# A fused adaLN, token-routing, mixture-of-experts and FP4 kernel on one core: half of six tiles' expert sums on ScalarE and GpSimd, the front norms applied by ScalarE, Silu for the last three FFN units, and new instruction orders

## The diff under test

1. For experts 1, 3, 5 and 7 of the first three chunks, VectorE's `acc` is replaced by two steps: `wg` on ScalarE multiplies `down`'s PSUM result by the gate into one of two buffers and frees the PSUM bank, and `ag` on GpSimd adds that buffer to `acc`. VectorE's next `acc` waits for `ag`.
2. The two norms ahead of the projection and of the experts: VectorE computed `(x - mean) * rstd` per tile; now it computes only the shift `-mean * rstd` of a group, and ScalarE applies scale and shift (`n1c`, `n2c`).
3. In units 5, 6 and 7 ScalarE computes Silu at once instead of Tanh, and VectorE multiplies once instead of twice (`hh`).
4. `FAR_NORM` is empty, so the units' own norms stay on VectorE and the steps `fn` and `fm` do not occur.
5. The four orders are new. `spare` matmuls go from 66 to 34. On ScalarE the exponentials `expc.1`, `expl.1` and `expc.2` now stand next to each other. Chunk 4's `gelu` steps now have Silu steps (`gact.5.0`, `gact.5.1`) between them where they had Tanh steps.
6. The output buffer `yo` is laid over `n1T`.

```diff
+BY_SILU = (5, 6, 7)
+FAR_NORM = ()
+FAR_SUM = tuple((c, e) for c in (0, 1, 2) for e in (1, 3, 5, 7))
...
 ACT_ORDER (before, parts)
-expc.1.0 ... expl.1.0 gelu.0.14 ... expc.2.0 fqm.1.0 gelu.1.4-5 ... expl.2.0 hqm.0.0 gtanh.1.0
-gelu.4.0 gtanh.5.0 gelu.4.1 hqT.2.0 gelu.4.2 hqm.4.1 gelu.4.3 gtanh.5.1 gelu.4.4 fqm.6.0 gelu.4.5
-hqT.3.0 gelu.4.6-7 hqm.5.0 h2T.6.0 hqT.4.0 gtanh.6.0 fqm.7.0 hqT.4.1 h2T.7.0 hqm.6.0 gtanh.7.0
 ACT_ORDER (after, parts)
+gelu.0.13 expc.1.0 expl.1.0 expc.2.0 wg.0.5 gelu.0.14-15 ... expl.2.0 gelu.1.11-13
+gelu.4.0 gact.5.0 gelu.4.1 hqT.2.0 gelu.4.2-3 gact.5.1 hqm.4.1 gelu.4.4-5 fqm.6.0 hqT.3.0 gelu.4.6-7
+h2T.6.0 hqm.5.0 hqT.4.0 gact.6.0 hqT.4.1 fqm.7.0 h2T.7.0 hqm.6.0 hqT.5.0 gact.7.0
...
 POOL (GpSimd)
+                elif kind == "ag":
+                    _, first, tiles = CHUNKS[a]
+                    j = N_AG[(kind, a, i)] - 1
+                    pool.wait_ge(down_done, MOE[(a, i)] + 1)
+                    nc.gpsimd.tensor_tensor(acc[:, first:first + tiles, :], acc[:, first:first + tiles, :],
+                                            weigh[:, j % 2, 0:tiles, :], ALU.add).then_inc(summed, 1)
...
 ACT (ScalarE)
+                elif kind in ("n1c", "n2c"):
+                    ...
+                    act.wait_ge(shift_ready, N_SHIFT[(kind[0:2] + "B", a, 0)])
+                    for t in range(nb):
+                        src = hp[:, b0 + t, 0, 0:D] if kind == "n1c" else acc[:, b0 + t, :]
+                        last = A.activation(xh[:, k % 2, t, :], src, ACT.Identity, scale=rstd[:, n, t:t + 1],
+                                            bias=shift[:, n, t:t + 1])
+                    last.then_inc(xh_ready, 1)
...
+                elif kind == "wg":
+                    _, first, tiles = CHUNKS[a]
+                    j = N_WG[(kind, a, i)] - 1
+                    act.wait_ge(down_full, MOE[(a, i)] + 1)
+                    if j >= 2:
+                        act.wait_ge(summed, j - 1)
+                    for t in range(tiles):
+                        last = A.activation(weigh[:, j % 2, t, :], down_ps[:, t, :], ACT.Copy,
+                                            scale=gate[:, first + t, i:i + 1])
+                    last.then_inc(down_done, 1)
...
+                    if a in BY_SILU:
+                        A.activation(gth[:, j % 2, :], aux("gu", a, i, 0)[:, 0:I], ACT.Silu
+                                     ).then_inc(aux_taken("gu", a, i, 0), 1)
...
 DVE (VectorE)
-                for t in range(GROUPS[a][1]):
-                    last = V.tensor_scalar(xh[:, k % 2, t, :], src(t), mv[:, n, t, 0:1], rstd[:, n, t:t + 1],
-                                           ALU.subtract, ALU.mult)
-                last.then_inc(xh_ready, 1)
+                V.scalar_tensor_tensor(shift[:, n, 0:w], mv[:, n, 0:w, 0], -1.0, rstd[:, n, 0:w], ALU.mult, ALU.mult
+                                       ).then_inc(shift_ready, 1)
...
+                    if (a, i - 1) in FAR_SUM:
+                        dve.wait_ge(summed, N_AG[("ag", a, i - 1)])
...
+                    if a not in BY_SILU:
+                        dve.wait_ge(gth_ready, N_TANH_G[("gact", a, i)])
+                        V.scalar_tensor_tensor(dst, src, 1.0, aux("gu", a, i, 0)[:, 0:I], ALU.add, ALU.mult
+                                               ).then_inc(aux_taken("gu", a, i, 0), 1)
+                        src = dst
...
+                    V.tensor_tensor(dst, src, aux("gu", a, i, 1)[:, 0:I], ALU.mult).then_inc(aux_taken("gu", a, i, 1), 1)
```

More of the change, by code:

```diff
@@ L60 @@
 PE_ORDER = """
[L61 to L65, removed]
@@ L76 @@
-dn.2.0 down.4.4 up.4.6 down.4.5 up.4.7 down.4.6 dn.3.0 down.4.7 h2T.6.0 hqT.4.0 gu.6.0 hqT.4.1 dn.4.0
-spare.10.12 h2T.7.0 dn.4.1 gu.7.0 hqT.5.0 hqT.6.0 spare.2.13 dn.5.0 spare.4.14 dn.6.0 hqT.7.0 spare.3.15 dn.7.0
+mod.0.0 modh.0.1 modh.0.0 spare.9.0 wT.0.0 hT.0.0 spare.2.1 hr.0.0 mod.0.1 srow.0.0 scol.0.0 wM.0.0 spare.8.2
+place.0.0 hT.1.0 hr.1.0 perm.0.0 srow.1.0 perm.0.1 scol.1.0 spare.5.3 n1.0.0 mix.0.0 inproj.0.3 inproj.0.0-2
+place.1.0 hT.2.0-1 attn.0.0 hr.2.0 perm.1.0 srow.2.0 perm.1.1 n2.0.0 n1.1.0 logits.0.0 inproj.1.0 up.0.0 scol.2.0
@@ new lines @@
+inproj.1.1 up.0.1 mix.1.0 up.0.2 inproj.1.3 gateT.0.0 up.0.3 inproj.1.2 down.0.0 bias2.0.0 down.0.1 up.0.4-5
+attn.1.0 down.0.2-3 up.0.6 place.2.0 down.0.4 up.0.7-8 n2.1.0 perm.2.0 down.0.5 perm.2.1 logits.1.0 down.0.6-7
+up.0.9 soft.0.0 up.0.10 down.0.8 up.0.11 down.0.9 n1.2.0 up.0.12-13 inproj.2.0 down.0.10 up.0.14 down.0.11 perm.2.2
+up.0.15 inproj.2.2 down.0.12-13 up.1.0-1 inproj.2.1 down.0.14-15 wqT.0.0 mix.2.0 perm.2.3 gateT.1.0 inproj.2.3
+h2T.0.0 wqT.0.1 down.1.0 soft.1.0 bias2.1.0 up.1.2-3 attn.2.0 down.1.1 up.1.4 gu.0.0 up.1.5 down.1.2-3 up.1.6
@@ new lines @@
+h2T.1.0 up.1.7-8 down.1.4-5 up.1.9 n2.2.0 down.1.6-7 gu.0.1 logits.2.0 up.1.10 down.1.8 up.1.11 gu.1.0 wqT.0.2
+down.1.9 up.1.12 h2T.2.0 up.1.13 down.1.10-11 up.1.14-15 down.1.12-13 gateT.2.0 up.2.0 down.1.14-15 up.2.1-2 gu.1.1
+down.2.0 up.2.3 bias2.2.0 up.2.4-5 down.2.1 gu.2.0 up.2.6 down.2.2-3 gu.2.1 up.2.7 down.2.4 soft.2.0 down.2.5
+up.2.8-9 down.2.6 up.2.10 down.2.7 h2T.3.0 up.2.11 down.2.8-9 up.2.12-13 down.2.10-11 hqT.0.0 up.2.14 down.2.12
+up.2.15 down.2.13 gu.3.0 down.2.14 up.3.0 down.2.15 up.3.1 gu.3.1 h2T.4.0 down.3.0 dn.0.0 up.3.2 down.3.1 up.3.3-4
@@ L78 @@
+down.3.2 up.3.5 gu.4.0 hqT.1.0 down.3.3 gu.4.1 down.3.4 gu.4.2 up.3.6 down.3.5 gu.4.3 up.3.7 down.3.6 dn.1.0 h2T.5.0
+down.3.7 up.4.0 gu.5.0 up.4.1 down.4.0 gu.5.1 up.4.2 hqT.2.0 down.4.1 up.4.3 dn.2.0 up.4.4 down.4.2-3 up.4.5 hqT.3.0
+down.4.4 up.4.6 down.4.5 up.4.7 h2T.6.0 down.4.6 dn.3.0 down.4.7 hqT.4.0 gu.6.0 dn.4.0 hqT.4.1 spare.2.4 dn.4.1
+spare.3.5 h2T.7.0 hqT.5.0 gu.7.0 spare.2.6 hqT.6.0 dn.5.0 spare.3.7 dn.6.0 hqT.7.0 dn.7.0
 """
 DVE_ORDER = """
-silu.0.0 lnA.0.0 mod.0.0 lnB.0.0 lnC.0.0 lnA.2.0 wbc.0.0 lnA.1.0 lnB.1.0 scol.0.0 wM.0.0 rank.0.0 lnC.1.0 pl.0.0
@@ L92 @@
-acc.4.1-2 hh.5.1 acc.4.3 hqb.4.1 fqb.6.0 yo.2.0 acc.4.4-5 hq.5.0 acc.4.6 yo.3.0 acc.4.7 fin.7.0 hqb.5.0 fq.7.0
-hh.6.0 fqb.7.0 yo.4.0 hq.6.0 yo.4.1 hqb.6.0 hh.7.0 hq.7.0 yo.5.0 hqb.7.0 yo.6.0 yo.7.0
+silu.0.0 mod.0.0 lnA.0.0 lnB.0.0 lnC.0.0 wbc.0.0 lnA.2.0 lnA.1.0 lnB.1.0 scol.0.0 lnC.1.0 rank.0.0 wM.0.0 pl.0.0
+lnB.2.0 n1A.0.0 lnC.2.0 n1B.0.0 scol.1.0 lnC.2.1 ix.0.1 mix.0.0 rank.1.0 yA.0.0-1 yB.0.0 pl.1.0 smA.0.0 attn.0.0
+n2A.0.0 n1A.1.0 n2B.0.0 n1B.1.0 ix.0.0 wq.0.0 smB.0.0 ix.1.1 lgA.0.0 lgB.0.0 yA.1.1 yA.1.0 scol.2.0 yB.1.0 mix.1.0
@@ new lines @@
+bias2.0.0 acc.0.0 wqb.0.0 attn.1.0 n2A.1.0 rank.2.0 smA.1.0 n2B.1.0 pl.2.0-1 wq.0.1 acc.0.2 n1A.2.0 n1B.2.0 smA.2.0
+fin.0.0 acc.0.4 smD.0.0 fq.0.0 wqb.0.1 fqb.0.0 yA.2.0 lgA.1.0 ix.2.0 fin.2.0 wq.0.2 acc.0.6 lgB.1.0 smB.1.0 yA.2.1
+mix.2.0 fin.1.0 yB.2.0 fq.1.0 ix.1.0 fqb.1.0 bias2.1.0 ix.2.1 acc.1.0 wqb.0.2 attn.2.0 smD.1.0 n2A.2.0 fq.2.0
+n2B.2.0 acc.1.2 fqb.2.0 hh.0.0 lgA.2.0 hh.0.1 hq.0.0 acc.1.4 lgB.2.0 hh.1.0 hqb.0.0 acc.1.6 smB.2.0 fin.3.0 fq.3.0
+bias2.2.0 hh.1.1 acc.2.0 hq.1.0 hqb.1.0 fqb.3.0 hh.2.0 acc.2.2 fin.4.0 fq.4.0 acc.2.4 hh.2.1 hq.2.0 smD.2.0 acc.2.6
@@ L94 @@
+fqb.4.0 hqb.2.0 hh.3.0 fin.5.0 acc.3.0 fq.5.0 acc.3.1 hh.3.1 yo.0.0 hq.3.0 acc.3.2 hh.4.0 acc.3.3 hqb.3.0 acc.3.4
+hh.4.1 fqb.5.0 hh.4.2 acc.3.5 hq.4.0 acc.3.6 yo.1.0 hh.4.3 hqb.4.0 acc.3.7 fin.6.0 acc.4.0 hh.5.0 fq.6.0 acc.4.1
+hq.4.1 acc.4.2 hh.5.1 acc.4.3 hqb.4.1 acc.4.4 fqb.6.0 yo.2.0 acc.4.5 hq.5.0 acc.4.6 yo.3.0 hqb.5.0 acc.4.7 fin.7.0
+fq.7.0 yo.4.0 hh.6.0 fqb.7.0 hq.6.0 yo.4.1 hqb.6.0 hh.7.0 hq.7.0 yo.5.0 hqb.7.0 yo.6.0 yo.7.0
 """
 ACT_ORDER = """
-silu.0.0 modh.0.0-1 mod.0.1 hT.0.0 hr.0.0 wT.0.0 srow.0.0 sign.0.0 hT.1.0 hr.1.0 perm.0.0-1 srow.1.0 n1.0.0
@@ L108 @@
-hqT.3.0 gelu.4.6-7 hqm.5.0 h2T.6.0 hqT.4.0 gtanh.6.0 fqm.7.0 hqT.4.1 h2T.7.0 hqm.6.0 gtanh.7.0 hqT.5.0 hqm.7.0
-hqT.6.0 hqT.7.0
+silu.0.0 modh.0.1 modh.0.0 wT.0.0 hT.0.0 hr.0.0 srow.0.0 mod.0.1 sign.0.0 hT.1.0 hr.1.0 perm.0.0 srow.1.0 perm.0.1
+n1c.0.0 n1.0.0 sign.1.0 tanh.0.0 u.0.1 u.0.0 tanh.0.1 hT.2.1 hT.2.0 hr.2.0 perm.1.0 srow.2.0 n2c.0.0 n1c.1.0
+expc.0.0 n2.0.0 n1.1.0 wqm.0.0 perm.1.1 tanh.1.0 expl.0.0 gelu.0.0 tanh.1.1 gelu.0.1-2 u.1.1 gateT.0.0 u.1.0
+gelu.0.3 sign.2.0 gelu.0.4-5 wg.0.1 gelu.0.6 n2c.1.0 gelu.0.7 perm.2.0 n2.1.0 perm.2.1 gelu.0.8 wg.0.3 gelu.0.9-10
@@ new lines @@
+n1c.2.0 wqm.0.1 gelu.0.11 n1.2.0 gelu.0.12 fqm.0.0 tanh.2.0 gelu.0.13 expc.1.0 expl.1.0 expc.2.0 wg.0.5 gelu.0.14-15
+gelu.1.0 perm.2.2 u.2.0 tanh.2.1 wg.0.7 wqT.0.0 gelu.1.1 gateT.1.0 perm.2.3 u.2.1 wqm.0.2 gelu.1.2-3 h2T.0.0 fqm.1.0
+wqT.0.1 gelu.1.4 gact.0.0 gelu.1.5-6 wg.1.1 gelu.1.7 n2c.2.0 fqm.2.0 gelu.1.8 n2.2.0 gelu.1.9 wg.1.3 gact.0.1
+h2T.1.0 gelu.1.10 expl.2.0 gelu.1.11-13 hqm.0.0 gact.1.0 wg.1.5 gelu.1.14-15 gelu.2.0 wqT.0.2 wg.1.7 gelu.2.1
+gateT.2.0 gact.1.1 h2T.2.0 gelu.2.2-5 gact.2.0 hqm.1.0 fqm.3.0 wg.2.1 gelu.2.6 gact.2.1 gelu.2.7-9 wg.2.3
@@ L110 @@
+gelu.2.10-12 h2T.3.0 gelu.2.13 wg.2.5 hqT.0.0 fqm.4.0 gelu.2.14-15 gact.3.0 hqm.2.0 wg.2.7 gelu.3.0-1 gact.3.1
```

(107 more changed lines are left out.)

73 lines of the change are left out of this document (19 added, 54 removed).

## The program it belongs to

```python
n1 = _ln(tok, ln1_w, ln1_b);  uv = n1 @ m_in_w            # tok: 128 chosen tokens of each of 8 batches
...
tok = tok + attn
n2 = _ln(tok, ln2_w, ln2_b)
gate = top-2 of softmax(n2 @ moe_r_w + moe_r_b), rescaled    # [N, 8], zero elsewhere
h1 = gelu(einsum('nd,edh->enh', n2, moe_w1) + moe_b1, approximate=False)
eo = einsum('enh,ehd->end', h1, moe_w2) + moe_b2
tok = tok + einsum('end,ne->nd', eo, gate)
...
x = x + ga * attn_ref(h)                                     # h = layernorm(x) * (1 + ca) + sa
h = _layernorm(x) * (1 + cb) + sb
g, y = fp4_linear(h, w_gate), fp4_linear(h, w_up)            # blockwise FP4 of both operands
x = x + gb * fp4_linear(silu(g) * y, w_down)
```

## Where the time went without the edit

| | |
|---|---|
| time before, median of 3 runs | 245.18 us (244.76 to 246.43) |
| span of the profiled execution | 243.2 us |
| busy, PE / PEld / DVE / ACT / POOL | 216.8 / 176.8 / 198.6 / 128.7 / 80.7 us |
| PE busy between 25 and 200 us | 165.8 of 175 us |
| PE busy from 225 us on, granted clock | 10.2 of 19 us, 0.77 |
| unread matmuls (`spare`, line 1085, 61 recorded) | 16.4 us busy |
| chain that ended last | DVE 47%, PE 35%, issue 9% |
| ScalarE's table loads | 10, at 1.28 us each |

### Its profile

How to read it: one execution, slowest core, us unless ns; L and a number is a source line. 1 busy time by engine, 2 the same in 40 slices (tenths; PEclk the granted TensorE clock), 3 DMA queues, 4 the chain that set the end, 5 groups by cost and what they waited for, 6 DMA issues and landing times.

```text
span 243.2 us, 4483 instructions
## 1 busy us (share of the span) xinstructions
PE 216.8 (89%) x1416; PEld 176.8 (73%) x1421; DVE 198.6 (82%) x657; ACT 128.7 (53%) x340; POOL 80.7 (33%) x103
## 2 busy tenths in 40 slices
PE   2998998998979999988999999989999998996970
PEld 1354667798968769867887788978878987984740
DVE  4789998999998999993875979969978996789950
ACT  2253656976925954653754545643555656542320
POOL 7591127501562100470021121012422250653861
PEclk9999999999988999999999999999999999999796
DMA  6699682200010000010000000000000000000100
GB/s 157 175 323 368 220 312 68 58 0 0 13 34 3 0 0 0 12 35 1 3 0 0 0 3 1 0 3 0 3 22 1 0 26 0 13 32 1 35 32 22
DMA packets 9126, 12.01 MB, mean 49 GB/s; under 512 B 1184, under 2 KB 5256, under 8 KB 9104
## 3 DMA queue, kind: packets, MB, share of 16 engines
q1 hardware_dynamic: 8080, 9.63, 12.0%
q0 software_dynamic: 1024, 2.10, 3.0%
HBM read 10.65 MB, written 1.07 MB: 48 GB/s over the span
## 4 chain that ended last, share of the span: by engine, by line
DVE 47%; PE 35%; issue 9%; DMA 2%; ACT 2%; POOL 2%; SPq 0%; DVEq 0%; ACTq 0%
PE aux_ps L1085 12%; PE up_ps L1085 11%; PE down_ps L1085 10%; DVE acc L1002 6%; DVE qa L797 4%; DVE q_am L784 3%; DVE stats L754 3%; PE aux_ps L1088 3%; DVE qa L798 2%; DVE hh L1058 2%; DVE hh L1054 2%; DVE ffa L1034 2%; DVE q_ri L786 2%; DVE qa L788 2%; DVE q_sc L785 1%
## 5 line engine op out<-in xcount | busy, mean ns | idle before, releaser
L693 ACT ACTIVATE h1T<-up_ps,par 128x256 f32<-128x256 f32 (+1 forms) x160 | 57.3, 429 | 39.4 <-PE up_ps L1085 37.7
L1085 PE MATMUL down_ps<-w_s,h1T 128*128 128x128 f32 x512 | 65.8, 279 | 5.0 <-DVE acc L1002 5.0
L1085 PEld LDWEIGHTS down_ps<-w_s,h1T 128*128 128x128 f32 x512 | 62.1, 193 | 9.9 <-issue 8.9
L1085 PE MATMUL up_ps<-n2T,w_s 128*128 128x256 f32 (+1 forms) x320 | 66.0, 344 | 0.9 <-ACT h1T L693 0.9
L1085 PEld LDWEIGHTS up_ps<-n2T,w_s 128*128 128x128 f32 x320 | 50.5, 193 | 6.9 <-issue 2.2
L1002 DVE SCALAR_TENSOR_TENSOR acc<-down_ps,gate,acc 128x128 f32<-128x128 f32 x64 | 20.1, 346 | 14.3 <-PE down_ps L1085 13.9
L504 POOL TENSOR_TENSOR rstd<-veps,half_pow 128x2 f32<-128x2 f32 (+3 forms) x17 | 15.2, 896 | 44.1 <-DVE veps L759 43.9
L410 POOL TENSOR_TENSOR hq<-qa,q_sc 128x704 f32<-128x704 f32 x7 | 9.7, 1391 | 42.9 <-DVE qa L798 42.9
L578 ACT ACTIVATE qb<-qa 128x704 f32<-128x704 f32 (+5 forms) x20 | 11.5, 573 | 22.9 <-DVE qa L788 22.9
L1085 PE MATMUL aux_ps<-w_guT,h2T 128*128 128x352 f32 x64 | 22.8, 480 | 0.0
L521 POOL DMA_INDIRECT xp<-x_dram,row_ix x16 | 16.3, 1022 | 16.5 <-DVE row_ix L904 13.2
(11 more groups left out here) (189 smaller groups left out, 340.1 us busy)
## 6 DMA issues: line engine op xcount, KB each, us to landing
w_s<-moe_w_dram SPq DMA_DIRECT2D x16, 256.0 KB, 5.5
mod_r<-mod_dram SPq DMA_DIRECT2D x1, 2048.0 KB, 7.6
mod_r<-mod_dram SPq DMA_DIRECT2D x1, 768.0 KB, 4.4
hx<-x_dram SPq DMA_DIRECT2D x2, 256.0 KB, 4.0
hx<-x_dram SPq DMA_DIRECT2D x1, 512.0 KB, 6.3
wmod_s<-wmod_dram SPq DMA_DIRECT2D x1, 256.0 KB, 4.6
w_in_s<-w_in_dram SPq DMA_DIRECT2D x1, 256.0 KB, 5.5
w_gu_s<-w_gu_dram SPq DMA_DIRECT2D x2, 128.0 KB, 5.6
```

The lines of the kernel that those rows point to most:

```text
L693: last = A.activation(h1T[:, m % 2, hc, 0:n], up_ps[j % UP_BANKS][:, h * n:(h + 1) * n], ACT.Gelu, bias=col("moe_b1", e * HC + hc))
L1085: return nc.tensor.matmul(o, lhsT=l, rhs=r, start=start, stop=stop)
```

## Measured

The edit saved 2.4% of the run time.

In the first series the new kernel takes 239.3 us (median of 4) against 244.97 us before: ratio 0.9755, 95% interval 0.9717 to 0.9793. In a second series, unchanged and beside fresh runs of the kernel before (244.95 us), its median of 6 is 242.25 us, the ratio 0.9871, interval 0.9825 to 0.9916. The two intervals do not meet. The new kernel is scattered more than the old one: one of its four executions in the first series took 247.0 us, and the six of the second took 240.7 to 248.6 us at a granted clock of 0.92 to 0.96 over the span, while the eleven of the kernel before took 243.9 to 246.7 us at 0.975 to 0.993. The ratios leave the most disturbed executions out.

A forecast was written before the change was run, and what follows sets the result against it. TensorE, nearly full mid-kernel, and VectorE were taken to pace the kernel, so only part of TensorE's gaps could return. Terms -4 - 1 - 1 + 1 + 0.5 gave about -4.5 us: 240.5 us, range 235.5 to 244.5.

The forecast's parts named there:

- the middle: Between 25 and 200 us, TensorE's gaps total 9.2 us; work taken off VectorE was to bring back about 4 us.
- the front: The norms at the start get one hop more, through ScalarE: about 0.5 us later where the first group is on the path.
- the tail: At the end, the last unit's chain is one 0.52 us product shorter and its neighbours another: about 1 us less.
- Three exponentials side by side on ScalarE: Four of ScalarE's table loads go mid-kernel, 5.1 us of its time; 1 us of it was counted as gain.
- Silu's loads: Five table loads around chunk 4's Gelus, 6.4 us of ScalarE between about 195 and 220 us; 1 us of TensorE delay counted.
- the way to a slower kernel: Five loads each stop two up banks 1.3 us; fewer spare matmuls lower the front's clock: about 248 us; slower by over 1%: 0.07.
- VectorE's relief: Sums (8.3 us), norm applications (5.5 us, shifts 1 us back) and products (2.1 us) leave VectorE: 15 us in all.

## Review

### Why the prediction held as a sum and missed in its terms

**What it said.** VectorE is relieved of about 15 us, ScalarE and GpSimd have room, but TensorE is nearly full, so about 4.5 us come back: 240.5 us, range 235.5 to 244.5. Measured: 239.3 us in one series of runs (ratio 0.9755), ratio 0.9871 in another. The direction was right and the sum lies between the two measurements, but the sum is right in good part by luck: in the profiled execution the middle gave 9.2 us where 4 were forecast, the front took 3.4 where 0.5 was forecast, and the tail gave nothing where 1 was forecast. These misses have opposite signs.

**The main cause.** TensorE, which runs the experts and with them the FFN of earlier chunks, is held up less: from the first chunk's bias matmul to the end of the last `down` matmul (here called the middle) it takes 159.2 us instead of 168.4 us. The new orders alone make 6.4 us of these 9.2 (162.0 us with all sums, norms and Tanh as before), the work moved off VectorE the other 2.8 us. One at a time, undone in the new kernel: the sums are worth 1.8 us, the norms 1.5 us, Silu 0.5 us; these overlap, as all three together are worth 2.8. TensorE's idle time in the middle fell from 8.9 to 4.6 us by the orders and to 3.3 us with the moves. Its largest waits for VectorE between 47 and 215 us are the `down` matmuls' for a sum (`acc`) and, before, the one for a norm (`xh`). For whom, us in total, times, longest, in the kernel before, with the new orders alone and in the new kernel:

```profile
PE down_ps L1085 <- DVE acc L1002: 5.0, 8, 1.8
PE aux_ps L1088 <- DVE xh L770: 2.4, 2, 1.7
...
PE down_ps L1179 <- DVE acc L1081: 2.4, 6, 0.5
...
PE down_ps L1168 <- DVE acc L1070: 2.6, 3, 1.4
```

So the orders halved the wait for a sum with every sum still on VectorE, and moving 24 of the 64 sum operations away left it as it was. Which of the many shifted steps does this is not shown. Neither half is much of a gain by itself in the whole time: the new orders alone reach a ratio of 0.9964, as the front takes back what the middle gives (52.8 for 47.2 us), and the moves at hand-picked places in the old orders 1.0414 (254.8 us). There TensorE waited 5.9 us for ScalarE's norms, and in two more waits (2.3 and 3.3 us) ScalarE's queue had stood at a sum before what TensorE needed.

**The middle, forecast at -4 us from TensorE's gaps.** This is the step that failed by size: it is -9.2 us, or about -8 if 1 us is set aside that only moved across the mark (in the new orders eight `down` matmuls, 1.0 us, precede the first bias matmul). The bound was drawn from TensorE's idle time alone, 9.2 us between 25 and 200 us. In the middle idle time did fall, from 8.9 us to 3.3 us (each stretch less TensorE's busy time in it). But TensorE's busy time fell too, by 3.5 us, where the forecast counted gaps alone: 1.0 us is the matmuls that moved across the mark, and another part is a fall of the clock that no longer happens. In the kernel before TensorE waited 1.69 us for VectorE's norm of the third group, and the granted clock between 70 and 75 us was 0.66, between its two levels of 1.2 and 2.4 GHz as a mean:

```profile
70.45 0.63 PE L1088 MATMUL aux_ps<-ident,xh 128*128 128x128 f32 x4 [1.69 <-DVE xh L770]
70.91 3.05 PE L1085 MATMUL up_ps<-n2T,w_s 128*128 128x256 f32 x8
```

In the new kernel the same eight `up` matmuls took 1.89 us, behind no wait:

```profile
70.32 0.63 PE L1171 MATMUL aux_ps<-ident,xh 128*128 128x128 f32 x4
70.79 1.89 PE L1168 MATMUL up_ps<-n2T,w_s 128*128 128x256 f32 x8
```

That is 1.2 us. That the wait brought the clock down is read from their order; with the moves in the old orders the clock was 0.76 and 0.68 behind waits of 2.8 and 3.3 us in the same way. No run tried it alone. The Trainium skill, "TensorE: Matmul & The Clock Gate", Part 1, says that the array's clock is low by default and that activity releases it. The rows above agree.

**Three exponentials side by side on ScalarE, forecast at -1 us.** Not told apart: no run moved them alone. The count of loads was right: four went, five came (11 in all, 10 before).

**Silu's loads, forecast at +1 us; and the tail, at -1 us.** A load does come at each switch between Silu and Gelu, five in all, as assumed, but the forecast cost of 1 us for TensorE is not there: TensorE waited only 0.5 us for ScalarE's Gelus in the whole middle, and with Tanh back in all units the middle is 0.5 us longer. The tail did not shorten (27.7 us, 27.6 before): the last unit's output multiply waited for the store that had to free its buffer, 3.01 us here and 2.41 us before. What VectorE saved ahead of it went into that wait.

```profile
231.28 0.29 DVE L1156 TENSOR_TENSOR n1T<-aux_ps,mod_r 128x128 f32<-128x128 f32 x1 [3.01 <-DMA out_dram<-n1T,row_ix]
```

**The front, forecast at +0.5 us for the hop of the norms through ScalarE.** Wrong: the first bias matmul comes 3.4 us later in the profiled run and 5.3 to 12.7 us later in others with the new orders. Three parts are told apart. The hop costs 0.9 us: with the norms back on VectorE the first expert matmul came at 43.6 us, and at 44.5 us in an execution of the new kernel with a like clock (39.95 us before). The clock (0.70 to 0.93 between 25 and 50 us, 1.00 before) costs more: with 25 unread matmuls added, it was 1.00 from the first group's count of chosen tokens to the first expert matmul, and that part took 22.0 us instead of 24.9 us at 0.83 (20.1 us at 1.00 in the kernel before). In the profiled execution of the new kernel it took 22.8 us at 0.93, which puts 0.8 us of its 3.4 on the clock. The added matmuls cost 4.0 us ahead of that part, so the time did not come back. And 1.0 us is the eight `down` matmuls that moved across the mark. About 1 us is left to the new order, and which step of it is late stays open. That fewer unread matmuls bring the clock down fits, but is not shown apart from the new order. The forecast had the clock's fall only as the way to a slower kernel; in part it happened.

**VectorE's relief, forecast at 15 us.** The moved operations are gone as counted, but by the groups' busy times they are 11.8 us (sums 7.3, norms 4.6 less 2.2 for the shifts, products 2.1). VectorE's busy time fell only 5.8 us: the new orders alone raised it by 4.4 us (198.6 to 203.0) and the moves took 10.2 us off (to 192.8). Operations that meet GpSimd's on the way take longer (last section).

### What to carry to other kernels

Work moved between engines that run fixed orders can need the orders remade with it: here the orders alone were worth 0.4% in the whole time, the moves at one set of places in the old orders lost 4%, and both together gave 1.3 to 2.4%. Cut both traces at the same pieces of work before explaining a difference of spans: the middle repeated to 0.1 us and told parts of 0.5 us apart, where whole times were scattered by several us. And where one engine is nearly full, its busy time is no floor: here 1.2 us of it lay in eight matmuls at a lowered clock behind a wait of 1.7 us.
